# Output products of the last attention: float32 products against three float16 products of split operands

### What is the reference?

```python
def _L3_cond_ref(x, c, W_mod, b_mod, W_qkv, W_out, b_out, W1, b1, W2, b2):   # 16 heads of 64, INNER = 1024
    mod = jax.nn.silu(c) @ W_mod + b_mod
    sh_msa, sc_msa, g_msa, sh_mlp, sc_mlp, g_mlp = jnp.split(mod, 6, axis=-1)
    # _attention: q, k, v from x @ W_qkv; softmax(q k^T / 8) v; concatenated heads @ W_out + b_out
    x = x + g_msa * _attention(_modulate(_layernorm(x), sh_msa, sc_msa), W_qkv, W_out, b_out)
    x = x + g_mlp * _ff(_modulate(_layernorm(x), sh_mlp, sc_mlp), W1, b1, W2, b2)
    return x
```

### Which lines change?

The product with `W_out` is computed from operands split in two float16 parts each: hi x hi, lo x hi and hi x lo, added up in PSUM. The weights are split on VectorE behind the norm of layer 2's MLP, scaled by 256; a unit's output is scaled by 16, rounded to float16 on ScalarE (`act3_pair_hi`), and its rest is taken on VectorE (`dve3_pair_lo`), in the body after the one that divides it. The gate takes the scales back. The float32 output now has two slots, in `sq`. The denominators of the last unit move ahead of batch 0's last product, and one more product of batch 1 goes ahead of the variance of the LayerNorm.

```diff
--- before.py
+++ after.py
@@ -42,6 +42,7 @@
 WSC = 256.0
 SUMC = 1024.0
+OSC = 16.0
...
@@ -133,7 +135,11 @@
-        pair_out = big[:, 1, :, :].rearrange("p g (u t) -> p (g u) t", t=T)
+        pair_parts = big[:, 1, :, :].rearrange("p g n -> p (g n)").bitcast(F16).rearrange("p (i u t) -> p i u t", i=2, t=T)
+        pair_hi, pair_lo = pair_parts[:, 0, :, :], pair_parts[:, 1, :, :]
+        wo_parts = w_op1.rearrange("p c n -> p (c n)").bitcast(F16).rearrange("p (i c n) -> p i c n", i=2, n=D)
+        wo_hi, wo_lo = wo_parts[:, 0, :, :], wo_parts[:, 1, :, :]
+        pair_out = sq
...
@@ -1715,8 +1723,13 @@
 
         def pe3_join(pe, b, c):
 
-            pe.wait_ge(pair3_out, NB * c + b + 1)
-            last = nc.tensor.matmul(ps[:, b, :], w_o3[:, c, :], pair_out[:, NB * c + b, :], start=(c == 0), stop=(c == NC - 1))
+            u = NB * c + b
+            pe.wait_ge(wo_split, 3)
+            pe.wait_ge(pair_hi_ready, u + 1)
+            for n, w in enumerate((wo_hi, wo_lo)):
+                nc.tensor.matmul(ps[:, b, :], w[:, c, :], pair_hi[:, u, :], start=(c == 0 and n == 0), stop=False)
+            pe.wait_ge(pair_lo_ready, u + 1)
+            last = nc.tensor.matmul(ps[:, b, :], wo_hi[:, c, :], pair_lo[:, u, :], start=False, stop=(c == NC - 1))
             if c == NC - 1:
                 last.then_inc(out3_ps, 1)
 
@@ -1764,6 +1777,10 @@
         def act3_inverse(act, u):
             act.wait_ge(den3_log, u + 1)
             nc.scalar.activation(inv3, inv3, ACT.Exp, scale=-1.0).then_inc(den3_inv, 1)
+
+        def act3_pair_hi(act, u):
+            act.wait_ge(pair3_out, u + 1)
+            nc.scalar.mul(pair_hi[:, u, :], pair_out[:, u % 2, :], OSC).then_inc(pair_hi_ready, 1)
 
         def act3_values(act, u):
             act.wait_ge(v3_ps, u + 1)
@@ -1783,6 +1800,8 @@
             if u:
                 act3_log(act, u - 1)
                 act3_inverse(act, u - 1)
+            if u >= 2:
+                act3_pair_hi(act, u - 2)
             if u + 2 < UNITS:
                 act3_split(act, u + 2, 1)
             if u + 1 < UNITS:
@@ -1825,7 +1844,21 @@
         def dve3_divide(dve, u):
             dve.wait_ge(den3_inv, u + 1)
             dve.wait_ge(pv3_ps, u + 1)
-            nc.vector.tensor_tensor(out=pair_out[:, u, :], in0=ps[:, 2, :], in1=inv3, op=ALU.mult).then_inc(pair3_out, 1)
+            if u >= 2:
+                dve.wait_ge(pair_lo_ready, u - 1)
+            nc.vector.tensor_tensor(out=pair_out[:, u % 2, :], in0=ps[:, 2, :], in1=inv3, op=ALU.mult).then_inc(pair3_out, 1)
+
+        def dve3_pair_lo(dve, u):
+            dve.wait_ge(pair_hi_ready, u + 1)
+            nc.vector.scalar_tensor_tensor(out=pair_lo[:, u, :], in0=pair_out[:, u % 2, :], scalar=OSC, in1=pair_hi[:, u, :],
+                                           op0=ALU.mult, op1=ALU.subtract).then_inc(pair_lo_ready, 1)
+
+        def dve3_out_weights(dve):
+            nc.vector.tensor_scalar(wo_hi, w_o3[:, :, :], WSC, None, ALU.mult).then_inc(wo_split, 1)
+            nc.vector.tensor_scalar(gate3[:, :], mods[:, 14, :], 1.0 / (WSC * OSC), None, ALU.mult).then_inc(wo_split, 1)
+            dve.wait_ge(wo_split, 1)
+            nc.vector.scalar_tensor_tensor(out=wo_lo, in0=w_o3[:, :, :], scalar=WSC, in1=wo_hi,
+                                           op0=ALU.mult, op1=ALU.subtract).then_inc(wo_split, 1)
 
         def dve3_body(dve, u):
             ahead, project = u + 1 < UNITS, u + 2 < UNITS
@@ -1840,6 +1873,8 @@
                     dve3_maxima(dve, u + 1, t)
             if u:
                 dve3_divide(dve, u - 1)
+            if u >= 2:
+                dve3_pair_lo(dve, u - 2)
             if project:
                 dve3_split(dve, u + 2, 1)
                 dve3_values(dve, u + 2)
@@ -1895,15 +1930,15 @@
                 pe3_outputs(pe, UNITS - 1, k)
                 pe3_join(pe, 0, 4 + k)
             pe3_outputs(pe, UNITS - 1, 3)
+            pe3_denominators(pe, UNITS - 1)
             pe3_join(pe, 0, NC - 1)
             for c in range(3):
                 pe3_join(pe, 1, c)
             norm3b.centre(pe, 0, stream3)
-            pe3_denominators(pe, UNITS - 1)
-            pe3_join(pe, 1, 3)
-            pe3_join(pe, 1, 4)
+            for c in range(3, 6):
+                pe3_join(pe, 1, c)
             norm3b.variance(pe, 0)
-            for c in range(5, NC):
+            for c in range(6, NC):
                 pe3_join(pe, 1, c)
             mlp3.norm_up(pe, stream3)
 
@@ -1919,8 +1954,10 @@
             for u in range(UNITS):
                 act3_body(act, u)
             act3_sum_hi(act, UNITS - 1)
+            act3_pair_hi(act, UNITS - 2)
             act3_log(act, UNITS - 1)
             act3_inverse(act, UNITS - 1)
+            act3_pair_hi(act, UNITS - 1)
             norm3b.act_skewed(act)
 
         def attention3_dve(dve):
@@ -1936,12 +1973,15 @@
             def join(b):
                 dve.wait_ge(out3_ps, b + 1)
                 dve.wait_ge(biased3, b + 1)
-                nc.vector.scalar_tensor_tensor(out=xT[:, b, :], in0=ps[:, b, :], scalar=mods[:, 14, b:b + 1],
+                dve.wait_ge(wo_split, 3)
+                nc.vector.scalar_tensor_tensor(out=xT[:, b, :], in0=ps[:, b, :], scalar=gate3[:, b:b + 1],
                                                in1=xb[:, b, :], op0=ALU.mult, op1=ALU.add).then_inc(stream3, 1)
 
             dve3_sum_lo(dve, UNITS - 1)
+            dve3_pair_lo(dve, UNITS - 2)
             join(0)
             dve3_divide(dve, UNITS - 1)
+            dve3_pair_lo(dve, UNITS - 1)
             norm3b.apply(dve, 0)
             join(1)
             norm3b.apply(dve, 1)
@@ -2054,6 +2094,7 @@
                 dve3_weights(dve, 0)
                 join2.dve(dve)
                 norm2b.dve(dve)
+                dve3_out_weights(dve)
                 mlp2.dve(dve)
                 norm3a_dve(dve)
                 attention3_dve(dve)
```

More of the change, by code:

```diff
@@ L124, in build_program @@
         bo2 = sb("bo2", [P, 1])
+        gate3 = sb("gate3", [P, NB])
         xT = sb("xT", [P, NB, T])
@@ L1510, in build_program @@
         den3_log, den3_inv, pair3_out = sem("den3_log"), sem("den3_inv"), sem("pair3_out")
+        pair_hi_ready, pair_lo_ready = sem("pair_hi_ready"), sem("pair_lo_ready")
+        wo_split = sem("wo_split")
         probs3 = big[:, 0, :, :].rearrange("p (s h) (k t) -> p s h k t", s=2, t=T)
```

### What did one profiled run look like?

The page is one execution under the profiler, slowest core; times in us unless marked ns, Lnnn a source line. Parts: engine busy times, 40 slices in busy tenths (PEclk is TensorE's granted clock), DMA queues, the critical chain, the costliest instruction groups (busy, mean ns, idle before and its releaser), DMA issues.

```text
span 532.9 us, 8558 instructions
## 1 busy us (share of the span) xinstructions
PE 496.4 (93%) x3382; PEld 186.4 (35%) x3384; DVE 346.9 (65%) x567; ACT 329.7 (62%) x438; POOL 178.9 (34%) x180
## 2 busy tenths in 40 slices
PE   5989999999999879999999878999999999999996
PEld 4544443233333222222223333343333433333333
DVE  5699987217637989999412277877877778772121
ACT  1538778573244378888966476677676677674153
POOL 5005544330000000000202217765677755777020
PEclk9999999999999999999999999999999999999999
DMA  6341217000002122000000000000000000000001
GB/s 190 89 119 55 63 35 217 1 0 0 1 0 59 50 60 55 17 11 25 2 15 2 0 15 1 16 2 15 16 1 17 2 15 1 1 1 0 1 0 39
DMA packets 20825, 16.11 MB, mean 30 GB/s; under 512 B 2305, under 2 KB 19890, under 8 KB 20786
## 3 DMA queue, kind: packets, MB, share of 16 engines
q1 hardware_dynamic: 19298, 13.87, 9.4%
q10 hardware_dynamic: 1488, 1.70, 1.0%
HBM read 10.85 MB, written 4.72 MB: 29 GB/s over the span
## 4 chain that ended last, share of the span: by engine, by line
PE 72%; DVE 18%; ACT 5%; DMA 2%; issue 2%; SPq 1%; POOL 0%; another core or an unknown queue 0%; DVEq 0%; ACTq 0%
PE ps L1644 11%; DVE neg_max L1034 10%; PE ps L1625 8%; PE ps L856 7%; PE ps L807 4%; PE ps L572 4%; PE ps L1551 4%; PE ps L1592 3%; PE ps L841 3%; PE ps L1719 3%; PE ps L506 3%; PE ps L567 3%; PE ps L1633 3%; PE ps L1314 2%; PE ps L1570 2%; PE ps L502 2%
## 5 line engine op out<-in xcount | busy, mean ns | idle before, releaser
L1034 DVE TENSOR_REDUCE neg_max<-ps 128x1 bf16<-128x512 f32 (+3 forms) x256 | 134.5, 586 | 13.6 <-PE ps L807 6.8
L1091 ACT ACTIVATE big<-ps 128x1024 f32<-128x1024 f32 (+1 forms) x112 | 105.9, 967 | 23.6 <-PE ps L841 23.5
L1817 DVE TENSOR_REDUCE neg_max<-ps 128x2 bf16<-128x1024 f32 x64 | 78.5, 1229 | 25.2 <-PE ps L1592 25.2
L1749 ACT ACTIVATE big<-ps 128x1024 f32<-128x1024 f32 x64 | 63.7, 1021 | 24.6 <-PE ps L1633 24.3
L1857 POOL TENSOR_TENSOR hid<-hid,big 128x1024 f32<-128x1024 f32 x32 | 75.4, 2357 | 6.3 <-ACT big L1749 1.5
L1644 PE MATMUL ps<-big,w_ada 128*64 128x512 f32 x256 | 64.9, 606 | 0.0
L1857 POOL TENSOR_TENSOR hid<-big 128x1024 f32<-128x1024 f32 x16 | 41.9, 2621 | 59.3 <-ACT big L1749 59.3
L856 PE MATMUL ps<-big,v_pad 128*32 128x256 f32 (+3 forms) x704 | 61.2, 428 | 0.5
L1161 POOL COPY v_pad<-v_all 128x128 f32<-128x128 f32 x16 | 4.6, 293 | 153.6 <-PE ps L856 88.9
L807 PE MATMUL ps<-k_pad,q_st 64*128 64x512 f16 (+3 forms) x256 | 43.4, 344 | 8.2 <-DVE neg_max L1034 5.0
L841 PE MATMUL ps<-q_exp,k_pad 64*128 64x512 f16 (+3 forms) x256 | 41.2, 339 | 4.3 <-DVE k_lo L705 1.1
(11 more groups left out here) (227 smaller groups left out, 827.6 us busy)
## 6 DMA issues: line engine op xcount, KB each, us to landing
k_pad<-stacked SPq DMA_DIRECT2D x56, 32.0 KB, 1.8
w_pair<-in_L_cond_W_qkv SPq DMA_DIRECT2D x8, 192.0 KB, 2.8
stacked<-hid SPq DMA_DIRECT2D x8, 128.0 KB, 2.4
stacked<-q_hi SPq DMA_DIRECT2D x8, 128.0 KB, 2.3
stacked<-k_hi SPq DMA_DIRECT2D x8, 128.0 KB, 2.4
q_st<-stacked SPq DMA_DIRECT2D x2, 384.0 KB, 3.5
w_up<-in_L_cond_W SPq DMA_DIRECT2D x3, 256.0 KB, 4.3
w_down<-in_L_cond_W SPq DMA_DIRECT2D x3, 256.0 KB, 4.9
```

The source lines that it names most:

```text
L1034: nc.vector.tensor_reduce(neg_max[:, i % 2, t, at:at + 1], ps[:, self.max_bank(m, h), self.max_place(ts, t)], AX_X, ALU.max, negate=True). ...
L1091: nc.scalar.activation(probs[:, i % 2, e:GH:2, at:at + n], ps[:, bank:bank + 2, 0:n], ACT.Exp, scale=self.scale).then_inc(self.exp_done.se ...
L1749: nc.scalar.activation(probs3[:, u % 2, :, k, :], ps[:, bank:bank + 2, :], ACT.Exp, scale=DW ** -0.5).then_inc(exp3_done, 1)
L1817: nc.vector.tensor_reduce(neg_max3[:, u % 2, t, :, 0], ps[:, bank:bank + 2, :], AX_X, ALU.max, negate=True).then_inc(max3_taken, 1)
```

### How fast was the old version?

| | |
|---|---|
| median of 3 runs | 538.58 us (538.25 to 539.3) |
| the profiled execution's own time | 534.63 us, span 532.9 us |
| TensorE busy over the span | 496.4 us (93%), granted clock 0.999 |
| from 320 to 480 us, the last attention's bodies | TensorE 158.32 of 160 us, VectorE 124.69, ScalarE 111.62 |
| from 480 to 512 us, last body and the products with `W_out` | TensorE 30.91 of 32 us, VectorE 7.28, ScalarE 10.62 |
| VectorE idle before the MLP's sum of layer 2 (L613 at 297.43 us) | 7.23 us |
| one `dve3_divide` (L1828, 128x512) | 0.68 us |

### What did the forecast say?

TensorE was taken to bound the kernel where the change acts, 480 to 512 us. Gains of 2.0 and 0.65 us made 2.65 us, less 0.3 us allowed for the bodies: 536.2 us, range 535.0 to 538.3.

### Did it help?

Run time went up by 2.5%.

The changed kernel took 547.92 us (median of 4 runs, 544.94 to 552.97) beside 538.41 us (median of 4 runs, 533.16 to 539.3) for the kernel before, 9.5 us more. The ratio on record, which is not the quotient of these two medians (1.018), is 1.0254, with a 95% interval of 1.0187 to 1.0321: slower, by 10 to 17 us. That is clear of the noise; whether it is over 2% is not settled. The 25 runs of the kernel before that stand beside the experiments have a median of 535.32 us, and to that the changed kernel's median is as 1.0235. The profiled execution took 544.94 us, span 543.2 us, 10.3 us more than the span before.

A forecast was written before the change was run, and what follows sets the result against it.

The forecast's parts named there:

- the price of the rest: VectorE, each unit: the rest of its output costs 0.7 us more, by the divide's 0.68 us.
- 0.3 us for all bodies: Attention bodies: ScalarE's rounding hidden, 0.1 us per unit of VectorE's rest may show; 0.3 us allowed in all.
- The strongest way to the other side: Bodies: VectorE's row maxima pace them, each 0.7 us paid in full in 14 bodies, 9.8 us, 545.7 us; slower 0.08.
- The seven products of batch 0: Tail, before the last unit's outputs end: from 7.2 us to five of 0.76 and a pair of 1.41, 2.0 us off.
- From there to the variance product: Last unit's outputs to variance product: seven products for six, with centring and denominators 7.0 to about 6.3 us, 0.65 off.
- Behind it: After the variance product: little gained, batch 1's sum starting 3.7 us later, set by rstd and VectorE's apply too.
- ScalarE's 0.6 us for the rounding: ScalarE, each unit: about 0.6 us more, hidden because ScalarE stood idle 1.48 us there in an earlier body.
- splitting the weights: VectorE: an estimated 2 to 3 us, fitting its 7.23 us of idle time.

### Why was the prediction wrong?

**The outcome and its cause.** A gain of 2.4 us was forecast (536.2 us), and the kernel became slower, 547.92 us, by a ratio of 1.0254. The main cause is the place and the operands of one VectorE operation, the rest of a unit's output. It reads two tensors from SBUF, and it was put right behind the divide, where GpSimd is in the last of its three sums of probabilities. There it waits until GpSimd's running sum has ended: 2.57 us for 0.68 us of work, in every second body. With the same operation at the end of the body, behind GpSimd's sums, the kernel took 0.9939 of the time of the kernel before (0.9898 to 0.9979). With the operation left in its place but one input taken from PSUM (a kernel whose rests are not the right ones, but which does the same work) it ran in 0.68 us all 14 times, each time while GpSimd was summing, and the ratio was 0.9952 (0.9909 to 0.9994). One such operation put alone into the kernel before made that 1.0358 times as long (1.0302 to 1.0414).

The Trainium skill, SBUF — State Buffer, section "Who interferes with whom", says that a VectorE instruction with two SBUF inputs contends with a GpSimd instruction that reads SBUF, and that one with at most one SBUF input, outside the two-port modes, doesn't. The traces agree on both: 2.57 us beside 0.68 us, by the side of one input alone.

**From 1.9 us held to 2.9 us lost in a pair of bodies.** The rest stands ahead of the splits of the keys and of the queries on VectorE. Held for 1.9 us (2.57 less 0.68), it made the split of the keys come 3.09 us after the divide's start instead of 1.25 us, and with the splits the next products for the maxima and all that VectorE does behind them came late. The next such thing is the float16 rest of GpSimd's sums, which has two SBUF inputs too. It came 6.66 us after the divide's start instead of 5.43 us, 1.23 us later, while GpSimd's first sum of the next unit came where it always had, 6.17 us after it (before 6.18). So the rest of the sums now began 0.5 us behind that sum instead of 0.75 us ahead of it, and took 2.94 us instead of 1.22. The 1.23 us that it came late and the 1.72 us that it took longer are 2.95 us; the body became 2.89 us longer. In the next body GpSimd had just ended when the rest began, both operations ran at full speed, and then it began anew: from one divide to the next 11.22 and 14.11 us by turns, where it had been 11.22 us each time; six long ones, 17.3 us. That the second wait is the first one's doing is seen in the runs: with the rest moved, left out, or fed from PSUM the rest of the sums took 1.22 us in all 16 cases.

**The step that failed: the price of the rest.** The prediction took 0.7 us for it from the divide, which took 0.68 us. That is its length when nothing holds it (0.68 us), and yet not its price, because the divide reads PSUM and SBUF, and the rest reads SBUF twice. The split of the keys, taken as the neighbour that it pushes, has an input in PSUM as well. The nearest row of the right kind was the rest of the sums, 1.22 us for 1024 columns, and in the kernel before it always began before GpSimd's sum did. The prediction says nothing of GpSimd, whose rows in the kernel before show what was to come (start, duration, instruction):

```profile
444.29 4.85 POOL L1857 TENSOR_TENSOR hid<-hid,big 128x1024 f32<-128x1024 f32 x2
...
446.44 0.68 DVE L1828 TENSOR_TENSOR big<-ps,hid 128x512 f32<-128x512 f32 x1
...
451.87 1.22 DVE L1822 SCALAR_TENSOR_TENSOR q_st<-hid,q_st 128x1024 f16<-128x1024 f32 x1
...
452.62 2.67 POOL L1857 TENSOR_TENSOR hid<-big 128x1024 f32<-128x1024 f32 x1 [3.47 <-ACT big L1749]
```

GpSimd's second and third sum of a unit run from 444.29 to 449.14 us, and the divide at 446.44 us is in the middle of that.

**The step that followed from it: 0.3 us for all bodies.** The prediction thought that 0.1 us a body might show, by the 0.57 us that VectorE stood idle ahead of the split of the keys, and allowed 0.3 us for all. For an operation of 0.68 us that was about right: in the bodies in which the rest ran at full speed, and in all of them with one input from PSUM, a body stayed at 11.22 us. It was 17.4 us instead, since the operation was 1.9 us longer in every second body and its delay called up another.

**The strongest way to the other side had nearly the time, but not the cause.** It said that VectorE's maxima pace the bodies, so that 0.7 us a body would be paid in full, 9.8 us, 545.7 us. That this is near the 547.92 us measured is luck. VectorE's load of 0.7 us more didn't pace the bodies: the same load with one input from PSUM cost nothing. So its chance of 8% for slower was a chance for something that didn't happen, and the way that did happen had none.

**What was right.** TensorE bounds the tail up to the variance product of the LayerNorm, and one of the 16 products with `W_out`, as three float16 products, takes 0.65 us in a run where the float32 product took 0.9. The seven products of batch 0 in and behind the last body were to give 2.0 us; the chain of waits from the last body's first scores to the end of the last unit's outputs fell from 19.28 to 17.26 us. From there to the variance product 0.65 us was forecast and 1.03 us came (6.96 to 5.93 us). Behind it 0.2 us more came. ScalarE's 0.6 us for the rounding was hidden, as said (with the rest left out and the rounding kept the bodies stayed at 11.22 us), and splitting the weights took 2.4 us of VectorE's idle time in the MLP ahead. With the rest out of GpSimd's way the whole change gave 0.6% (0.2 to 1.0), 3.3 us, where 2.35 us was forecast, 2.65 us of the tail less 0.3 us of the bodies.

### What carries over to other kernels?

Before pricing a VectorE operation by a row of the same size, look where its inputs lie. If both tensors are in SBUF, read GpSimd's rows over the slot: what counted here was whether one of GpSimd's sums, which read SBUF, was running when it started, and how long that sum still had. Moving it a few instructions, to where GpSimd was idle, or reading one input from PSUM, gave all the time back. A line whose least and greatest durations are far apart at one shape, or an untouched line that became longer, is the sign to look for in the trace.

### What did the runs show of the hardware?

The wait is part of the instruction's own duration, so the profile shows it as busy VectorE and not as a wait: the 128x512 operation has 0.68 or 2.57 us, the 128x1024 one 1.22 or 2.94 us. In the chain of waits 1.81 us of the former appear as "issue", time in which the engine waited for nothing that the profile shows.

It goes both ways. In the changed kernel GpSimd's first sum of a unit took 2.35 us when it began ahead of VectorE's rest of the sums, and 2.67 us when it began at 437.95 us, inside the rest of the sums that ran from 437.20 to 438.41 us. In the kernel before nearly all of them paid this (median 2.67 us); no engine is seen to wait for GpSimd there from 320 to 480 us, so nothing shows that it cost time.

A wait of this kind can fall into a rhythm. The period of the kernel was 11.22 us with no collision, and with a collision one body was long and the next was clear of it, so that an average (1.64 us) stood for durations of which none was near it.
